# Gate logits with the small matrix as weights in four column groups, and the mixed tile scaled by the scalar engine

**Profile.** The page is one execution under the profiler, slowest core; times in us unless marked ns, Lnnn a source line. Parts: engine busy times, 40 slices in busy tenths (PEclk is TensorE's granted clock), DMA queues, the critical chain, the costliest instruction groups (busy, mean ns, idle before and its releaser), DMA issues. The chain is left out here.

```text
span 1479.7 us, 24822 instructions
## 1 busy us (share of the span) xinstructions
PE 1297.6 (88%) x8361; PEld 984.7 (67%) x8361; DVE 955.2 (65%) x1701; ACT 674.3 (46%) x1232; POOL 540.7 (37%) x459
## 2 busy tenths in 40 slices
PE   7888656659999999939999999978999999999995
PEld 3444456658888888727788777865767777777553
DVE  7899559858999999835667666666622222222296
ACT  4454349947777777723343344331112332323214
POOL 4556500014555555533332223211324444444211
PEclk9999778879999999959999999988999999999998
DMA  5799686643333333312223322114011111111254
GB/s 118 188 241 266 190 228 182 193 139 101 101 94 99 99 87 95 102 34 74 65 68 103 104 65 65 62 58 131 15 57 65 61 63 62 65 61 63 93 183 135
DMA packets 147244, 158.19 MB, mean 107 GB/s; under 512 B 63408, under 2 KB 112144, under 8 KB 145616
## 3 DMA queue, kind: packets, MB, share of 16 engines
q1 hardware_dynamic: 132688, 123.30, 28.2%
q0 software_dynamic: 8224, 29.11, 7.6%
q10 hardware_dynamic: 6240, 4.53, 1.0%
HBM read 104.59 MB, written 42.86 MB: 100 GB/s over the span
## 5 line engine op out<-in xcount | busy, mean ns | idle before, releaser
L2641 DVE TENSOR_TENSOR hidden<-unit_psum,gate 128x352 f32<-128x352 f32 x71 | 37.3, 525 | 202.9 <-ACT gate L2604 202.9
L2022 POOL TENSOR_TENSOR scores<-scores,score_max 128x1024 f32<-128x1024 f32 x32 | 60.7, 1896 | 190.8 <-DVE score_max L1951 190.8
L552 PE MATMUL proj_psum<-window,arena 128*128 128x128 f32 x512 | 78.8, 326 | 47.1 <-ACT filtered L687 33.3
L1876 ACT ACTIVATE scoresT<-mix_attend_psum 128x512 f32<-128x512 f32 x64 | 38.1, 598 | 177.5 <-PE mix_attend_psum L1770 177.5
L687 ACT ACTIVATE filtered<-proj_psum 32x512 f32<-32x512 f32 x168 | 98.6, 587 | 32.6 <-PE proj_psum L552 28.6
L2418 POOL DMA_INDIRECT arena<-x_rows,token_of_slot x71 | 68.9, 970 | 121.2 <-PE unit_psum L2530 104.2
L479 PE MATMUL proj_psum<-filtered 128*128 128x512 f32 x192 | 94.9, 642 | 20.3 <-DMA filtered<-in_xT 13.7
L552 PEld LDWEIGHTS proj_psum<-window,arena 128*128 128x128 f32 x512 | 75.7, 238 | 50.3 <-issue 48.6
L2555 PE MATMUL unit_psum<-wd,hiddenT 128*128 (+1 forms) x426 | 104.0, 380 | 0.7 <-ACT hiddenT L2612 0.7
L734 DVE SCALAR_TENSOR_TENSOR filtered<-proj_psum,conv_taps,filtered 128x508 f32<-128x508 f32 (+1 forms) x144 | 95.0, 732 | 12.0 <-ACT filtered L599 12.0
L2536 PE MATMUL unit_psum<-wg,rowsT 128*128 x284 | 97.1, 465 | 0.6 <-ACT rowsT L2598 0.6
(11 more groups left out here) (284 smaller groups left out, 3185.1 us busy)
## 6 DMA issues: line engine op xcount, KB each, us to landing
arena<-in_fir SPq DMA_DIRECT2D x32, 384.0 KB, 3.8
neg_decay_blocks<-in_gw1s POOLq DMA_DIRECT2D x8, 1280.0 KB, 10.4
ndg<-filtered SPq DMA_DIRECT2D x8, 1024.0 KB, 5.9
arena<-ndg SPq DMA_DIRECT2D x16, 512.0 KB, 3.9
arena<-in_ctxT SPq DMA_DIRECT2D x16, 512.0 KB, 3.9
arena<-outs SPq DMA_DIRECT2D x32, 256.0 KB, 3.0
window<-value SPq DMA_DIRECT2D x32, 192.0 KB, 4.1
filtered<-in_xT SPq DMA_DIRECT2D x8, 512.0 KB, 6.2
```

The costliest lines, as they stand in the source:

```text
L552: mm = pe.matmul(fir_psum[:, half_of(n), TC * w + c, :], toep[:, w, c, :], window[:, u, :, TC * w + c, :], start=True, stop=True)
L2022: pool.tensor_tensor(sc[:, i % 2, t, :, :], sc[:, i % 2, t, :, :], wide(mx[:, t, :], [128, XH, L], 2), ALU.subtract).then_inc(shifted[t], 1)
```

**Timings so far.**

| | before |
|---|---|
| time, median of 3 runs | 1476.22 us (1475.16 to 1476.49) |
| the profiled execution's own time | 1481.4 us |
| its span | 1479.7 us |
| TensorE busy (share of the span) | 1297.6 us (88%) |
| VectorE busy | 955.2 us (65%) |
| ScalarE busy | 674.3 us (46%) |
| GpSimd busy | 540.7 us (37%) |
| mean granted TensorE clock | 0.943 |

**Reference program.**

```python
logits = gelu(gate_in @ gW1 + gb1, approximate=False) @ gW2 + gb2      # gW2: 512 x 20
logits = logits.reshape(b, Ln, H, P)
tau = softplus(log_tau) + 0.5
probs = softmax(logits / tau[:, None], -1)
...
o = einsum('blhp,blhpd->blhd', probs, paths)
o = o * rsqrt(mean(o * o, -1, keepdims=True) + 1e-05) * norm_w
return o.reshape(b, Ln, D) @ Wo
```

**Patch.** The logits are made in two steps. First, `gw2`, padded with zeros to 32 columns, is the weights: four products (one for each 128 rows of the hidden layer) write to four groups of 32 PSUM partitions. ScalarE copies this tile to SBUF, and a second product with a selection matrix adds the four groups, turns the result to tokens on partitions, and multiplies by 1/tau. The bias is multiplied by 1/tau once, ahead of the loop. The sums go to another PSUM bank, the second product stands behind `delta_rows` in TensorE's order, and `scores` waits for the bank instead of `cross_blocks`. Apart from this, the mixed tile is scaled by its inverse norms in eight ScalarE activations of 64 columns, no longer in one VectorE multiply.

```diff
+            def logit_parts(j, u):
+                i = 2 * j + u
+                pe.wait_ge(gelu_done, 2 * (i + 1))
+                for m in range(GH // 128):
+                    mm = pe.matmul(psum[QUART * m:QUART * m + QUART, LOGITS, 0:P * L], M.gw2[:, m, :], hid[:, m, :],
+                                   start=True, stop=True)
+                mm.then_inc(parts_mm, 1)
+
             def logits(j, u):
                 i = 2 * j + u
-                pe.wait_ge(gelu_done, 2 * (i + 1))
-                for t in range(P):
-                    for m in range(GH // 128):
-                        mm = pe.matmul(psum[:, LOGITS, t * H * NP:t * H * NP + H * NP], hid[:, m, t * L:t * L + L],
-                                       M.gw2[:, m, :], start=(m == 0), stop=(m == GH // 128 - 1))
+                pe.wait_ge(parts_kept, i + 1)
+                if is_first(j) and u == 0:
+                    pe.wait_ge(sel_made, 3)
+                pe.wait_ge(shifted, i)
+                for t in range(P):
+                    mm = pe.matmul(psum[:, SUMS, t * H * NP:(t + 1) * H * NP], part[:, t * L:t * L + L], sel[:, :, :].rearrange("p h f -> p (h f)"),
+                                   start=True, stop=True)
                 mm.then_inc(logits_mm, 1)
...
-                             (hidden_stats(1), 2), (solve_rows(3), 1), (logits, 2), (hidden_x(0), 1), (delta_rows, 1),
+                             (hidden_stats(1), 2), (solve_rows(3), 1), (logit_parts, 2), (hidden_x(0), 1), (delta_rows, 1), (logits, 2),
                              (cross_blocks, 0), (hidden_x(1), 1))
...
+            def copy_parts(j, u):
+                i = 2 * j + u
+                act.wait_ge(parts_mm, i + 1)
+
+                act.wait_ge(logits_mm, i)
+                act.activation(part[:, :], psum[:, LOGITS, 0:P * L], ACT.Copy).then_inc(parts_kept, 1)
...
+            def scale_mix(j, u):
+                i = 2 * j + u
+                act.wait_ge(mix_power, i + 1)
+                for t in range(P):
+                    for h in range(H):
+                        cols = slice(h * DV, h * DV + DV)
+                        a = act.activation(mixed[:, t, cols], mixed[:, t, cols], ACT.Copy, scale=mix_r[:, t * H + h:t * H + h + 1])
+                a.then_inc(mix_scaled, 1)
...
-            staged_pair_loop(act, PAIRS, (square_delta, 1), (keep_cross, 0), (keep_rows(0), 0), (copy_mixed, 3), (norms, 1),
+            staged_pair_loop(act, PAIRS, (square_delta, 1), (keep_cross, 0), (keep_rows(0), 0), (scale_mix, 3), (copy_mixed, 3), (norms, 1),
                              (keep_rows(1), 0), (copy_stats, 1), (gelu(0), 1), (keep_rows(2), 0), (gelu(1), 1),
-                             (keep_rows(3), 0), (normalize, 3), (square_mix, 2), (exps, 1), (square_paths, 0))
+                             (keep_rows(3), 0), (copy_parts, 1), (normalize, 3), (square_mix, 2), (exps, 1), (square_paths, 0))
...
-                                  psum[:, LOGITS, 0:P * H * NP].rearrange("p (b n) -> p b n", b=P),
-                                  wide(M.gb2[:, :], [128, P, H * NP], 1), ALU.add).then_inc(logits_step, 1)
-                dve.wait_ge(logits_step, 3 * i + 1)
-                dve.tensor_tensor(lg[:, :, :, :], lg[:, :, :, :],
-                                  wide(wide(M.inv_tau[:, :], [128, H, NP], 2), [128, P, H, NP], 1),
-                                  ALU.mult).then_inc(logits_step, 1)
-                dve.wait_ge(logits_step, 3 * i + 2)
+                                  psum[:, SUMS, 0:P * H * NP].rearrange("p (b n) -> p b n", b=P),
+                                  wide(bias[:, :], [128, P, H * NP], 1), ALU.add).then_inc(logits_step, 1)
+                dve.wait_ge(logits_step, 2 * i + 1)
...
-            def scale_mix(j, u):
-                i = 2 * j + u
-                dve.wait_ge(mix_power, i + 1)
-                own = heads(mixed[:, :, :].rearrange("p b w -> p (b w)"))
-                dve.tensor_tensor(own, own, wide(mix_r[:, :], [128, P * H, DV], 2), ALU.mult).then_inc(mix_scaled, 1)
...
                              (shift_logits, 2), (mix_norm, 3), (probabilities, 2), (scale_delta, 1), (scale_mix, 3),
+                             (shift_logits, 2), (mix_norm, 3), (probabilities, 2), (scale_delta, 1),
```

More of the change, by code:

```diff
@@ L259, in project_and_filter @@
         cleared = sem("constants_cleared")
+        gw2_blank = sem("gw2_blank")
         ident_set = sem("ident_set")
@@ L676, in _ @@
             act.dma_start(M.wo[:, :, :], M.wo_dram.rearrange("(k p) n -> p k n", p=128)).then_inc(constants_in, 16)
-            act.dma_start(M.gw2[:, :, :], M.gw2_dram.rearrange("(k p) n -> p k n", p=128)).then_inc(constants_in, 16)
+            act.wait_ge(gw2_blank, 1)
+            act.dma_start(M.gw2[:, :, 0:H * NP], M.gw2_dram.rearrange("(k p) n -> p k n", p=128)).then_inc(constants_in, 16)
             keep_rows(last)
@@ L890, in _ @@
             pool.memset(M.plus_half[:, :], 0.5)
+            pool.memset(M.gw2[:, :, :], 0.0).then_inc(gw2_blank, 1)
             pool.memset(M.euler[:, :], 2.718281828459045)
@@ L962, in mix_paths @@
         hid = sb("gate_hiddenT", [128, GH // 128, P * L])
+        sel = sb("logit_selection", [128, H, NP])
+        bias = sb("logit_bias", [128, H * NP])
+        part = sb("logit_partsT", [128, P * L])
         lg = sb("gate_logits", [128, P, H, NP])
@@ L979, in mix_paths @@
         EVEN, ODD, CROSS, SOLVE, GATE, TAIL = 0, 1, 2, 4, 5, 7
-        DELTA, STATT, LOGITS = EVEN, CROSS, CROSS + 1
+        DELTA, STATT, LOGITS, SUMS = EVEN, CROSS, CROSS + 1, ODD
         gw1x_in = signal("gate_w1_x_in")
@@ L1006, in mix_paths @@
         gelu_done = signal("gelu_done")
+        sel_made = signal("logit_selection_made")
+        parts_mm = signal("logit_parts_mm")
+        parts_kept = signal("logit_parts_kept")
         logits_mm = signal("logits_mm")
@@ L1108, in scores @@
                 pe.wait_ge(delta_kept, i)
+                if not is_early(j, u, 2):
+                    pe.wait_ge(logits_step, 2 * i - 3)
                 for t in range(P):
@@ L1123, in cross_blocks @@
                     pe.wait_ge(statT_kept, i - 1)
-                    pe.wait_ge(shifted, i - 1)
                 for t in range(P):
@@ L1299, in step @@
                     act.wait_ge(hidden_mm, 2 * i + g + 1)
-                    act.wait_ge(logits_mm, i)
+                    act.wait_ge(parts_mm, i)
                     for m in (2 * g, 2 * g + 1):
@@ L1398, in shift_logits @@
                 dve.tensor_tensor(lg[:, :, :, :].rearrange("p b h f -> p b (h f)"),
-                                  psum[:, LOGITS, 0:P * H * NP].rearrange("p (b n) -> p b n", b=P),
-                                  wide(M.gb2[:, :], [128, P, H * NP], 1), ALU.add).then_inc(logits_step, 1)
-                dve.wait_ge(logits_step, 3 * i + 1)
-                dve.tensor_tensor(lg[:, :, :, :], lg[:, :, :, :],
-                                  wide(wide(M.inv_tau[:, :], [128, H, NP], 2), [128, P, H, NP], 1),
-                                  ALU.mult).then_inc(logits_step, 1)
-                dve.wait_ge(logits_step, 3 * i + 2)
+                                  psum[:, SUMS, 0:P * H * NP].rearrange("p (b n) -> p b n", b=P),
+                                  wide(bias[:, :], [128, P, H * NP], 1), ALU.add).then_inc(logits_step, 1)
+                dve.wait_ge(logits_step, 2 * i + 1)
                 dve.tensor_reduce(hsum[:, 0, :, :], lg[:, :, :, :], AX.X, ALU.max).then_inc(logits_step, 1)
-                dve.wait_ge(logits_step, 3 * i + 3)
+                dve.wait_ge(logits_step, 2 * i + 2)
                 dve.tensor_tensor(lg[:, :, :, :], lg[:, :, :, :], wide(hsum[:, 0, :, :], [128, P, H, NP], 3),
@@ L1480, in ln_shift @@
                                          op1=ALU.mult).then_inc(shift_made, 1)
+            temper = wide(M.inv_tau[:, :], [128, H, NP], 2)
+            dve.tensor_reduce(sel[:, :, :].rearrange("p h f -> p (h f)"),
+                              M.ident[:, :].rearrange("p (m c) -> p c m", m=GH // 128)[:, 0:H * NP, :], AX.X, ALU.add).then_inc(sel_made, 1)
+            dve.tensor_tensor(bias[:, :].rearrange("p (h f) -> p h f", h=H), M.gb2[:, :].rearrange("p (h f) -> p h f", h=H), temper,
+                              ALU.mult).then_inc(sel_made, 1)
+            dve.wait_ge(sel_made, 2)
+            dve.tensor_tensor(sel[:, :, :], sel[:, :, :], temper, ALU.mult).then_inc(sel_made, 1)
             staged_pair_loop(dve, PAIRS, (residual, 4), (sum_paths, 3), (ln_shift, 4), (mask_scores, 1), (path_sums(1), 0),
-                             (shift_logits, 2), (mix_norm, 3), (probabilities, 2), (scale_delta, 1), (scale_mix, 3),
+                             (shift_logits, 2), (mix_norm, 3), (probabilities, 2), (scale_delta, 1),
                              (delta_sums, 1), (square_sums, 1), (path_sums(0), 0))
@@ L2730, in program @@
             M.gw1s = mix("gw1s", [80, GH])
-            M.gw2 = mix("gw2", [128, GH // 128, H * NP])
```

(1 more changed line is left out.)

**Forecast.** VectorE was taken to set the mixing loop's 19.66 us a pair, TensorE following closely; a ring of about 19.8 us adds 2 us in fifteen pairs, filling and draining some 2: 1480 us, range 1467 to 1490.

**Effect.** Change in run time: +0.63%.

The changed kernel took 1484.39 us (median of 5 runs, 1481.00 to 1490.17), the kernel before 1476.22 us beside it. The ratio is 1.0063 with a 95% interval of 1.0037 to 1.0089: slower, by some 8 us. The span of the profiled execution went from 1479.7 to 1488.5 us.

What follows compares the result with a forecast made beforehand.

Steps and rivals of the forecast that it cites:

- The prices: Added work in the mixing loop: eight ScalarE scalings 2.0 us, column-group products 0.55, selection product 0.5, copy about 0.4.
- VectorE's relief turns into waiting: Mixing loop: VectorE could go down to 18.3 us a pair, but its gain turns into waiting.
- The loop: Mixing loop: about 19.8 us a pair, 0.15 us more than before, 2 us in fifteen pairs.
- three stretches of a ring: Mixing loop: shifted logits to output, output to next delta_rows, then to the sums' use; about 19.8 us a pair.
- the first stretch: Shifted logits to output: 8.8 us before, 0.24 less, 2.0 more for the scaling, 0.2 us of waits gone.
- The second: Output to the next delta_rows: 9.9 us less 1.4.
- the third: From the next delta_rows to the use of the sums: 2.4 us.
- The place of the selection product: On TensorE behind delta_rows: shifted logits come about 1.2 us later relative to delta_rows, with ScalarE's following work behind them.
- The wait for the transpose: ScalarE in the loop: its 2.60 us wait for the transpose is used up.
- Filling and draining: Before and after the mixing loop: filling and draining it add some 2 us.

**Why the prediction held in its main line, and where it missed.**

The main cause of the slower time is the scaling of the mixed tile on ScalarE. With it put back on VectorE and the new logits kept, the kernel took 1476.13 us, level with the kernel before (ratio 0.9987, interval 0.9969 to 1.0005); with it alone moved to ScalarE and the old logits, 1486.69 us (ratio 1.0050, 1.0030 to 1.0069). It costs in two places. In the drain, the last pairs behind the loop, nothing hides it: from the fourteenth of the sixteen logit additions to the attention stage the kernel before took 66.05 us, the changed one 70.99 us, and with the last three scalings alone put back on VectorE 66.08 us, and 1481.39 us in all. In the loop it takes away what the change gives: 19.47 us a pair with the scaling on VectorE, 19.76 us with it on ScalarE. Between these two kernels, which have the same logits, the traces show 3.3 us in eleven pairs of the loop and 5.7 us in the drain, 9.0 in all; the medians differ by 8.3 us.

The time, 1484.39 us, lies inside the range of 1467 to 1490 around 1480, and the direction was forecast. Step by step:

- The prices. Eight scalings were put at 2.0 us and took 2.00; the column-group products at 0.55 us and took 0.64; the selection product at 0.5 us and took 0.57; the copy of the parts (the tile that the column groups write) at 0.4 us and took 0.38. For the scaling, the Trainium skill, page "ScalarE: Activation LUTs", section "What ACT_TABLE_LOAD costs", gives a fixed part and a part per element for an activation, an extra for each pointer operand and an overlap of neighbours. An estimate from its figures (186 + 53 + 93 ns, less 93 ns of overlap for all but the first) is 2.0 us for eight of 64 columns; the trace agrees with 2.00 us.
- VectorE's relief turns into waiting. It was forecast that 1.3 us less work a pair on VectorE would not shorten the loop, and this held. VectorE's busy time fell from 194.5 to 183.2 us in the same 200 us, and it now waits about 0.7 us for the output product and 0.4 us for the logits in each pair, where it waited for neither.
- The loop. It was put at 19.8 us a pair, 0.15 more than before; it took 19.76 against 19.67, 0.09 more. That the figure is so near is luck, for the terms that it was added up from do not give it. They were three stretches of a ring: from the addition of the logits' bias to the output product 8.8 us, plus 2.0 for the scaling, less 0.24 and 0.2; from there to the next `delta_rows` 9.9 less 1.4; from there to the next addition 2.4. As they stand, these add up to 21.3 us. The step that failed is the first stretch: it was to grow by 1.6 us and shrank by 0.24, from 8.79 us (496.14 to 504.93) to 8.55 (499.34 to 507.89), since most of the scaling went where ScalarE had waited for the transpose. The second went from 10.13 us (504.93 to 515.06) to 8.90 (507.89 to 516.79), and the third came out at 2.34 (497.00 to 499.34). The row of the kernel before with the output product:

```profile
504.93 2.00 PE L1227 MATMUL mix_attend_psum<-wo,mixedT 128*128 128x256 f32 x8 [0.76 <-ACT mixedT L1327]
```

- The place of the selection product. The forecast gave part of the loop's length to the logits coming 1.2 us later, since the selection product stands behind `delta_rows`. This step held only for a small part. With the product moved ahead of `delta_rows` the loop took 19.67 us a pair, 0.10 less: about as much as the changed loop loses against the one before, but far from 1.2 us, and the time, 1486.04 us, was no shorter. ScalarE's own work, a table load that ended 0.4 us after the shifted logits were ready, held the exponentials at nearly the same point.
- The wait for the transpose. The forecast said that the scaling would use up ScalarE's 2.60 us wait for it. What could be filled was less: in 200 us that wait fell from 25.7 to 7.9 us and the wait for the shifted logits from 2.9 to 0.2, 2.05 us a pair together, while ScalarE's other named waits stayed at 13.4 us, and the scaling and the copy of the parts bring 2.4 us. With the scaling on ScalarE and the old logits, without that copy, the loop took 19.62 us a pair; the new logits make it 19.76, while with the scaling on VectorE they shorten it, from 19.67 to 19.47. So what closes the changed loop seems to be ScalarE's work in its exchange with TensorE; no run tested this by itself.
- Filling and draining. This term of the sum was put at 2 us in all and was mis-sized: the drain alone cost 4.94 us, and the stretch up to the third logits 0.84 us more. VectorE did the last three scalings in 0.72, 1.09 and 0.69 us, ScalarE needs 2.0 us for each, and the transposes stood waiting for the scaled tile, the first for 3.20 us where there was no wait before. From the sixteenth logits to the attention stage, where the last two scalings stand in the way, the changed kernel took 34.23 us and the one with the last three scalings on VectorE 31.70; the difference of 2.5 us is near twice the 1.3 us by which each scaling is longer. The output product behind the first scaling ran at the lower clock (3.78 us against 1.99), but with the last three scalings on VectorE it did so too (3.54 us), and that drain was as short as before. The drain holds more than half of the 8.8 us by which the two profiled executions differ.

The forecast split its loss evenly, 2 us in the loop and 2 us in filling and draining. The traces show 1 us in eleven pairs of the loop and 5 us in the drain; 1.8 us more lie ahead of the loop, of which the change explains 0.5. With the last three scalings on VectorE the medians give back 3.0 us and the traces 4.9. The 2 us between them are within the scatter of the runs (five of the changed kernel from 1481.00 to 1490.17 us, ten of the other from 1477.91 to 1485.51); the stages outside the mixing, too, differ by up to 4.5 us from one profiled execution to the next.

**What to carry to other kernels.**

A wait that an engine spends in the loop is room for more work only in the loop: the last turns, in which the other engines run dry, pay for the moved work in full, so price them one by one. An engine's idle time is not all room, either: ScalarE waited 42.0 of 200 us before, and 20.5 us of that went when it was given more work. So ask of each wait whether its end would move if the engine came later. Moving a step to another engine costs what it takes there: one VectorE multiply of 0.7 to 1.1 us became eight small activations of 2.0 us.

**What the runs showed of the hardware.**

- Column groups overlap well with four different moving tiles: eight instructions of 256 columns in four groups took 0.64 us, and eight of 256 columns over all 128 columns of weights 1.99 us in the same pair, a factor of 3.1. The Trainium skill, page "TensorE: Matmul & The Clock Gate", section "Why this matters for your kernels", states such overlap for outputs in distinct column groups; the trace agrees.
- The granted clock fell in the drain of the kernel before and of the changed one, but at different products. In the changed kernel TensorE's transpose waited 3.20 us for the scaled tile, and the eight output products behind it took 3.78 us, at a granted clock of 0.50 (1.2 GHz) from 624 to 629.3 us. In the kernel before, without such a wait, they took 1.99 us at the same place, at 1.00 (2.4 GHz); there the clock was at 0.50 from 626 us on, and the sixteen logit products that began at 625.56 us took 3.61 us, against 1.96 in the loop. With the last three scalings put back on VectorE the wait was 1.72 us, and the output products still took 3.54 us. With the scaling alone on ScalarE the granted clock between 620 and 630 us was 0.50, against 0.77 in the kernel before. What the clock costs in the drain was not measured apart from the waits.
